# Edge rows projected during the first sort, and padded item tables, in a four-layer graph network on one core

## The chip, the cores and the metric

One core of a Trainium2 chip runs the whole program. The metric is the device time of one execution in microseconds. Before the change it is 3665.05 us, the median of three runs (3663.66 to 3669.73).

## The reference

Four graph layers run in turn over 3125 nodes with 64 features and 53,125 directed entries (25,000 edges both ways, and a loop at each node), each with a residual and a LayerNorm with relu ahead of it:

```python
h = relu(layernorm(x)); x = x + L0(h, edge_index, edge_attr_32, ...)   # sums, maxima, means of edge rows by source
h = relu(layernorm(x)); x = x + L1(h, edge_index, ...)                 # attention with 8 heads, softmax by destination
h = relu(layernorm(x)); x = x + L2(h, edge_attr_64, ..., src, dst)     # messages, mean by destination
h = relu(layernorm(x)); x = x + L3(h, edge_index, edge_weight, ...)    # signed propagation by source
```

The change touches two of them. In layer 1, `out = segment_sum(h[src] * alpha[:, :, None], dst)`, with `alpha` the softmax of the logits over the entries of a destination. In layer 2 the message of an entry is

```python
msg_in = concatenate([edge_emb, node_emb[senders], node_emb[receivers]], axis=-1)
h = silu(msg_in @ W1_msg + b1_msg)
```

so the product with `W1_msg` is a sum of three: the edge's 64 features by the first 64 rows of `W1_msg`, and one for each of the two nodes.

## The kernel before, in words

All is float32. The entries, with one row for each node, are padded to 128 x 440 and held in sorted order, partition by partition. Keys are sorted on chip: `sort_keys` is a bitonic sort of 128 x 512 keys, which DVE does along the rows (minimum and maximum, L324 and L325); for steps across partitions PE transposes four 128 x 128 blocks (L338), ACT copies them back (L345), and DVE goes on. In the first sort there are 14 such swaps. SP loads the keys, the nodes' x and zeroed tables there, and stores the sorted keys at the end.

Each layer then gathers one row for each sorted entry from DRAM. POOL does this with 440 indirect DMAs, each for 128 rows (one for each partition), in 10 blocks of 44 columns with two buffers: L626 for layer 0, L576 for layers 1, 2 and 3, L1044 for the edge rows of layer 2. The latter (`edge_gathers`) run on POOL while the other engines are in layer 1: a gathered block of rows of 66 words (64 edge features, the other node's number, one word more) is stored in sorted order in the DRAM tensor `rowsd` (L1035), from which layer 2 reads it block by block.

Layer 1's weighted sums (`layer1_sums`, pool l1a) go over 46 bodies of 14 items each; an item is one column of 128 entries. For each body SP fetches 14 columns of rows (`l1a_g`), DVE compares ranks (`place`, L1487) and multiplies by the softmax terms (`wt`, L1490), PE clears a bank with a zero product (L1472), multiplies the 14 items (L1474) and closes the bank (L1478), and DVE adds the bank to the sums (L1499). Two bodies stand in the loop, one for each buffer, and the first two are written out ahead of it. Where a product goes in the bank and which column it reads depends on the data: PE's sequencer loads 14 numbers for each of the two from the tables `item_slot` and `item_out` (both [1, 644] int32), with one load instruction each, by the helper `values` (its line is L1517).

Layer 2's gather (`layer2_gather`, pool l2g) takes each block of `rowsd` into `u`, from which POOL takes its indices (L566). PE transposes its 44 columns in groups of four (L1846), ACT copies the result (L1870), PE multiplies by the edge part of `W1_msg` (`wm`, L1854), and ACT copies the product into `proj` (L1873). DVE spreads the receivers' rows along the sorted entries by a scan (L1928), adds `proj` (L1933) and the gathered rows (L1936), ACT takes the silu (L1900), DVE sums by a second scan (L1940), and ACT packs the sums of a block (L1906), which SP stores. The last block is in three pieces of 22, 14 and 8 columns. In ACT's order the copies for block b + 1 stand in the midst of the work on block b.

The order on every engine is the order of the code; semaphores tie the engines together, and stages end with a meeting of engines, except where POOL runs ahead.

Of the kernel before, what the change touches and what calls it, by code (L numbers as in the profile page):

```python
# [43 lines left out]
ITEMS = IB * BODIES  # L44
R0 = 36
# [4 lines left out]
FLAT = TB + 1  # L50
LAST = ((0, 22), (22, 14), (36, 8))
# [29 lines left out]
def build(nc, a, out):  # L81
    top = ExitStack()
    with top:
# [27 lines left out]
        K.item_out = sb("item_out", [1, ITEMS], I32)  # L111
        K.body_w = sb("body_w", [1, BODIES], I32)
        K.item_slot = sb("item_slot", [1, ITEMS], I32)
# [9 lines left out]
        K.rowsd = dram("rowsd", (P, J, RE), I32)  # L123
        K.pairs = dram("pairs", (SORT_L,), I32)
# [6 lines left out]
        sort_keys(K, "s", K.a["nodess"], K.by_src.key, first=True)  # L131

        layer0_pass(K)
        layer0_finish(K)
# [94 lines left out]
def sort_keys(K, name, nodes, key, first=False, pairs=False, alone=False):  # L229
# [4 lines left out]
    with Phase(K, "sort" + name) as ph:  # L234
# [8 lines left out]
        loaded, consts, cleared, step, turned, swapped, done_, stored, blank, zeroed = ph.sems(  # L243
            "loaded", "consts", "cleared", "step", "turned", "swapped", "done", "stored", "blank", "zeroed")
        swaps = []

        with Step(nc, pool_ahead=not first) as block:
            @block.gpsimd
            def _(pool):
                if first:  # L250
                    nc.gpsimd.iota(K.cid[:, :], [[1, W]], base=KEY_ONE, channel_multiplier=W)
                    nc.gpsimd.memset(K.x[:, NT - 1, :], 0.0).then_inc(cleared, 1)
# [89 lines left out]
            def _(act):  # L342
                for m, (c, t, at) in enumerate(() if alone else swaps):
                    act.wait_ge(turned, m + 1)
                    nc.scalar.copy(t[:, :], turn_ps[m % 2][:, :]).then_inc(swapped, 1)  # L345

            @block.sync
            def _(sp):
# [4 lines left out]
                if first:  # L353
                    sp.dma_start(K.x[:, 0:NT - 1, :], K.a["x"][0:(NT - 1) * P, :].rearrange("(w p) d -> p w d", p=P)).then_inc(stored, 16)
# [12 lines left out]
                if first:  # L367
                    sp.wait_ge(zeroed, 64)

# [281 lines left out]
def layer0_sums(K, rows, gathered):  # L651
# [4 lines left out]
    with Phase(K, "l0s") as ph:  # L656
# [8 lines left out]
        with Step(nc, pool_ahead=True) as block:  # L665
            @block.sync
            def _(sp):
                for b in range(NBLK):
                    sp.wait_ge(packed, b + 1)
                    sp.dma_start(out[:, b * TB:(b + 1) * TB, :], sums[:, :, :]).then_inc(stored, 16)  # L670
                sp.wait_ge(stored, NBLK * 16)
# [140 lines left out]
def node_dense(K, name, feat, F, w1, hid, func, b1, w2, put, w1d=None, pool_ahead=False):  # L812
# [5 lines left out]
    with Phase(K, name) as ph:  # L818
# [6 lines left out]
        loaded, turned, moved, first, acted, second, used = ph.sems(  # L825
            "loaded", "turned", "moved", "first", "acted", "second", "used")
        two = w2 is not None
        nl = (w1 is not None) + 2 * two
# [197 lines left out]
def edge_gathers(K, ph, ring):  # L1026
# [3 lines left out]
    with Step(nc, meet=False) as block:  # L1030
        @block.gpsimd
        def _(pool):
# [4 lines left out]
            def gather(it, s, first):  # L1037
# [249 lines left out]
def layer1_items(K):  # L1287
# [4 lines left out]
    with Phase(K, "l1i") as ph:  # L1292
# [17 lines left out]
        with Step(nc, True) as block:  # L1310
# [9 lines left out]
            def _(dve):  # L1320
# [54 lines left out]
                v.tensor_copy(K.item_out[:, :], place[:, 0, :])  # L1375
# [4 lines left out]
                v.tensor_copy(K.item_slot[:, :], slot[:, :])  # L1380
# [52 lines left out]
def layer1_sums(K):  # L1433

    nc = K.nc
    with Phase(K, "l1a") as ph:
        g = ph.sb("g", [P, 2, IB, D + 1])
        place = ph.sb("place", [P, 2, IB, WIN])
# [6 lines left out]
        with Step(nc, True) as block:  # L1445
# [12 lines left out]
            def _(pe):  # L1458
                pe.wait_ge(zeroed, 1)

                def body(it, first):
                    for b in range(2):
                        n = it * 2 + b
                        slots = values(nc, K.item_slot[0:1, bass.ds(n * IB, IB)], mybir.EngineType.PE, IB - 1)
                        places = values(nc, K.item_out[0:1, bass.ds(n * IB, IB)], mybir.EngineType.PE, 512 + 6 * (D + 1))
# [17 lines left out]
            def _(dve):  # L1483
                v = nc.vector

                def weigh(n, b):
                    v.tensor_tensor(place[:, b], K.iot[:, 0:WIN].unsqueeze(1).to_broadcast([P, IB, WIN]),  # L1487
# [15 lines left out]
                v.memset(zero[:, :], 0.0)  # L1503
                v.drain().then_inc(zeroed, 1)
# [268 lines left out]
def layer2_gather(K, T):  # L1773

    nc = K.nc
    GRP = 4
    G = TB // GRP
    with Phase(K, "l2g") as ph:
# [5 lines left out]
        wm = ph.sb("wm", [D, D])  # L1784
        at = ph.sb("at", [D, 2, GRP * P])
        mix_banks = ph.ps("mix", (P, 6 * 512))
        proj = ph.sb("proj", [P, RING, TB, D])
# [541 lines left out]
```

## Time and profile before

| | |
|---|---|
| median of three runs | 3665.05 us |
| profiled execution's own time | 3665.63 us |
| its span in the trace | 3663.9 us |
| PE busy | 1098.6 us (30%) |
| DVE busy | 1376.8 us (38%) |
| ACT busy | 578.0 us (16%) |
| POOL busy | 2315.3 us (63%) |
| DMA moved | 225.39 MB, mean 62 GB/s |

A row of the page's groups gives line, engine, operation, what is written and read, the count, then busy time and the mean of one, then the idle time ahead of the group and what ended it. In the timeline a row gives start, duration, instruction, and in brackets the idle time ahead of it with its releaser; equal instructions in a row are one row with their count. A float32 product of one tile shows as two matmul instructions. In the stages of the trace the first sort ends at about 150 us, layer 0's gather runs from 156 to 770, layer 1's from 913 to 1480, layer 1's sums from 1650 to 2071, layer 2's gather from 2318 to 2876, and layer 3's from 3017 to 3575.

### The profile page before, as it was taken

How to read it: one execution, taken by the hardware profiler on the slowest of the kernel's cores; microseconds unless marked ns; L12 is line 12 of the kernel's file. 1: busy time of each engine (PE TensorE's matmuls, PEld its weight loads, DVE VectorE, ACT ScalarE, POOL GpSimd, SP SyncE). 2: the span in 40 equal slices, each digit the busy share in tenths (PEclk: the TensorE clock that was granted, in tenths of full speed). 3: DMA queues.
4: the chain of work that ended last, by engine and by line, in shares of the span. 5: the costliest groups of instructions: out<-in, count | busy, mean ns of one | idle time of the engine just before them, and what ended most of it. 6: DMA issues, size and time to landing. Idle time of an engine off the chain costs nothing. (4 is left out here: it accounts for less than half of the span.)

```text
span 3663.9 us, 19087 instructions
## 1 busy us (share of the span) xinstructions
PE 1098.6 (30%) x5260; PEld 894.1 (24%) x5261; DVE 1376.8 (38%) x1998; ACT 578.0 (16%) x589; POOL 2315.3 (63%) x2341
## 2 busy tenths in 40 slices
PE   0111200013000000247787785364565450000001
PEld 0111200012000000126676674353454330000001
DVE  7777741113840000363333312043243332435343
ACT  0000041111000000110000011244444331112110
POOL 0287877750777777376777760577777417777772
PEclk9999999997555555565555555555555555555555
DMA  3011121111355646213333221323323122222221
GB/s 39 8 21 14 16 81 46 46 46 22 48 57 59 65 54 61 29 25 108 89 90 105 67 62 31 69 84 116 116 84 115 60 34 69 68 84 80 73 85 35
DMA packets 203941, 225.39 MB, mean 62 GB/s; under 512 B 153023, under 2 KB 160544, under 8 KB 197609
## 3 DMA queue, kind: packets, MB, share of 16 engines
q0 software_dynamic: 74336, 117.21, 13.9%
q1 hardware_dynamic: 73066, 92.88, 8.5%
q10 hardware_dynamic: 56480, 14.64, 5.5%
q8 instruction: 20, 0.33, 0.0%
q14 instruction: 39, 0.32, 0.0%
HBM read 142.49 MB, written 82.10 MB: 61 GB/s over the span
## 5 line engine op out<-in xcount | busy, mean ns | idle before, releaser
L626 POOL DMA_INDIRECT l0g_rows<-in_rec_s,ents x440 | 482.8, 1097 | 283.4 <-DVEq L447 149.7
L1044 POOL DMA_INDIRECT ep_rows<-in_rec_d,ep_ring_idx x440 | 477.6, 1085 | 178.4 <-issue 131.0
L576 POOL DMA_INDIRECT l1g_rows<-tab,l1g_ring_idx x440 | 422.8, 961 | 139.3 <-issue 131.0
L576 POOL DMA_INDIRECT l2g_rows<-tab,l2g_ring_idx x440 | 415.8, 945 | 139.1 <-issue 131.0
L576 POOL DMA_INDIRECT l3g_rows<-tab,l3g_ring_idx x440 | 415.8, 945 | 139.2 <-issue 131.0
L1474 PE MATMUL l1a_pa<-l1a_g,l1a_wt 128*128 x1288 | 286.8, 419 | 0.0
L1474 PEld LDWEIGHTS l1a_pa<-l1a_g,l1a_wt 128*128 128x128 f32 x1288 | 278.2, 331 | 34.1 <-issue 34.1
L759 PE MATMUL colsums_nmp<-ident,colsums_nmb 128*64 128x128 f32 x4 | 1.4, 448 | 942.1 <-DVEq L777 942.1
L759 PEld LDWEIGHTS colsums_nmp<-ident,colsums_nmb 128*64 128x64 f32 x4 | 0.6, 206 | 942.6 <-DVEq L777 942.6
L1854 PE MATMUL l2g_pu<-l2g_wm,l2g_at 64*128 64x64 f32 x880 | 216.1, 424 | 5.5 <-ACT l2g_proj L1873 5.5
L1854 PEld LDWEIGHTS l2g_pu<-l2g_wm,l2g_at 64*128 64x128 f32 x880 | 195.8, 325 | 45.2 <-issue 45.2
L1846 PE MATMUL l2g_pt<-ident,l2g_u 128*66 128x128 f32 x440 | 117.1, 422 | 238.7 <-DMA l2g_u<-rowsd 125.6
L1155 DVE TENSOR_SCALAR entd<-eo_key 128x440 int32<-128x440 int32 x1 | 0.4, 390 | 443.9 <-DMA eo_key<-keyd 443.9
L1499 DVE TENSOR_TENSOR acc<-acc,l1a_pa 128x455 f32 x92 | 53.7, 625 | 245.5 <-PE l1a_pa L1478 245.5
L1926 DVE COPY l2g_mix<-l2g_q 128x64 f32<-128x64 f32 x12 | 2.7, 228 | 378.8 <-ACT l2g_mix L1896 378.8
L1391 PE MATMUL l1i_count<-l1i_cmp,l1i_ones 128*128 128x322 f32 x8 | 4.2, 697 | 457.7 <-DVEq L1347 457.7
L2234 DVE COPY l3g_filled<-l3g_q 128x65 f32<-128x65 f32 x10 | 2.3, 229 | 337.7 <-ACT l3g_filled L2212 337.7
L1846 PEld LDWEIGHTS l2g_pt<-ident,l2g_u 128*66 128x66 f32 x440 | 60.5, 163 | 263.3 <-issue 127.4
L1590 ACT COPY l1f_at<-l1f_pt 64x512 f32<-64x512 f32 x50 | 26.5, 578 | 558.6 <-PE l1f_pt L1570 558.6
L1391 PEld LDWEIGHTS l1i_count<-l1i_cmp,l1i_ones 128*128 128x128 f32 x8 | 2.5, 322 | 459.3 <-DVEq L1347 458.1
L1132 ACT COPY atp<-l1g_rows 128x704 f32 (+1 forms) x10 | 8.3, 828 | 571.8 <-DMA l1g_rows<-tab,l1g_ring_idx 571.8
L1490 DVE TENSOR_TENSOR l1a_wt<-l1a_place,item_ex 128x1792 f32<-128x1792 f32 x46 | 93.2, 2026 | 6.6
(529 smaller groups left out, 2797.3 us busy)
## 6 DMA issues: line engine op xcount, KB each, us to landing
l1a_g<-g SPq DMA_DIRECT2D x46, 455.0 KB, 3.3
rowsd<-ep_rows POOLq DMA_DIRECT2D x10, 1452.0 KB, 5.7
l2g_u<-rowsd SPq DMA_DIRECT2D x10, 1452.0 KB, 10.0
g<-l1g_rows ACTq DMA_DIRECT2D x10, 1430.0 KB, 22.3
sums<-l0s_sums SPq DMA_DIRECT2D x10, 1408.0 KB, 4.9
sums<-l3g_sums SPq DMA_DIRECT2D x10, 1408.0 KB, 4.9
sums<-l2o_sums SPq DMA_DIRECT2D x9, 1408.0 KB, 6.1
l0g_rows<-in_rec_s,ents POOLq DMA_INDIRECT x440, 2.4
```

The costliest lines, as they stand in the source:

```text
L576: nc.gpsimd.indirect_dma_start(out=ring.rows[:, s, j, :], out_offset=None, in_=table, in_offset=bass.IndirectOffsetOnAxis(ap=ring.idx[:, s ...
L626: nc.gpsimd.indirect_dma_start(out=rows[:, j, :], out_offset=None, in_=K.a["rec_s"], in_offset=bass.IndirectOffsetOnAxis(ap=K.by_src.ent[: ...
L1044: nc.gpsimd.indirect_dma_start(out=ring.rows[:, s, j, :], out_offset=None, in_=K.a["rec_d"], in_offset=bass.IndirectOffsetOnAxis(ap=ring.i ...
L1132: nc.scalar.copy(K.atp[:, block_cols(it, s), :], ring.rows[:, s, :, D + 1:D + 17]).then_inc(kept[s], 1)
L1391: lt = nc.tensor.matmul(count[i][:, 0:HI], ones[:, :], cmp[:, c, i * HI:(i + 1) * HI], start=(c == 0), stop=(c == 1))
L1474: nc.tensor.matmul(pa[b][:, bass.ds(places[u], D + 1)], wt[:, b, u].rearrange("p h s -> p (h s)"), g[:, b, bass.ds(slots[u], 1), :].rearra ...
L1490: v.tensor_tensor(wt[:, b], place[:, b].unsqueeze(2).to_broadcast([P, IB, H, WIN]), K.item_ex[:, :, bass.ds(n * IB, IB)].rearrange("p h i ...
L1499: last = v.tensor_tensor(sums, sums, pa[b][:, i * 512:i * 512 + SPAN], ALU.add)
L1590: nc.scalar.copy(at[:, w % 2, :, 4 * i:4 * i + 4, :], pt[w % 2][i][0:D, :].rearrange("c (m h s) -> c h m s", m=4, h=H)).then_inc(moved, 1)
L1846: lt = nc.tensor.transpose(pt[0:RE, k * P:(k + 1) * P], r[:, GRP * g + k, :], K.ident[:, :])
L1854: lt = nc.tensor.matmul(pu[:, k * D:(k + 1) * D], at[:, n % 2, k * P:(k + 1) * P], wm[:, :], start=True, stop=True)
L1926: v.tensor_copy(mix[:, :, 0], q[:, :])
```

## The change

1. The host gives two new inputs in place of `rec_d`: the edge features with features along the partitions (`edges_t`, 128 x 28,160, two columns of entries on the two halves of the partitions), and the other node's numbers (`others`). A new class `EdgeTable` works in the first sort: SP loads both, with the edge part of `W1_msg` twice on the diagonal of a 128 x 128 tile; PE multiplies in 55 units of four products; ACT copies each unit from PSUM into one of two stage buffers (rows of 66 words) and stores each full buffer (five units, 1320 KB) to the DRAM tensor `recp`. 20 units stand ahead of the first swap, and two or three behind each.
2. `edge_gathers` reads `recp`, with rows of the same width; so `rowsd` holds projected rows.
3. `layer2_gather` loses transposes, projections, their copies and `wm`; DVE adds the rows of `u` themselves. SP fetches a block of `u` ahead of the store that it followed before.
4. `item_out` and `item_slot` are [1, 46, 16]: 64 bytes for a body in place of 56.
5. In `layer1_sums` `place` lies in PSUM, with a copy of the ranks.
6. Semaphores that a stage doesn't use are no longer allocated.

```diff
-        K.item_out = sb("item_out", [1, ITEMS], I32)
+        K.item_out = sb("item_out", [1, BODIES, IBW], I32)
...
+        K.recp = dram("recp", (L, RE), I32)
...
+                if first:
+                    for i in range(AHEAD):
+                        edges.project(nc, pe, i)
                     pe.wait_ge(consts, 1)
...
                     last.then_inc(turned, 1)
+                    if first:
+                        for i in units_after(m):
+                            edges.project(nc, pe, i)
...
                     nc.scalar.copy(t[:, :], turn_ps[m % 2][:, :]).then_inc(swapped, 1)
+                    if first:
+                        for i in units_after(m):
+                            edges.keep(nc, act, i, K.recp)
...
+    def load(self, K, sp):
+        sp.dma_start(self.others[:, :], K.a["others"].rearrange("(p j) -> p j", p=P)).then_inc(self.listed, 16)
+        sp.wait_ge(self.blank, 2)
+        for i in range(2):
+            sp.dma_start(self.W[i * D:(i + 1) * D, i * D:(i + 1) * D], K.a["L2_gnn_W1_msg"][0:D, :]).then_inc(self.laid, 16)
+        cols = EB // 2 * P
+        for (b0, b1), landed in zip(LOADS, self.fetched):
+            sp.dma_start(self.at[:, b0:b1, :].rearrange("p b c -> p (b c)"), K.a["edges_t"][:, b0 * cols:b1 * cols]).then_inc(landed, 16)
+
+    def project(self, nc, pe, i):
+        b, r = i // 5, i % 5
...
+        if i >= 4:
+            pe.wait_ge(self.kept, i - 3)
+        for k in range(4):
+            c = r * 4 + k
+            last = nc.tensor.matmul(self.banks[i % 4][:, k * P:(k + 1) * P], self.at[:, b, c * P:(c + 1) * P], self.W[:, :],
+                                    start=True, stop=True)
+        last.then_inc(self.projected, 1)
+
+    def keep(self, nc, act, i, table):
...
+            if b >= STAGES:
+                act.wait_ge(self.stored[s], b // STAGES * 16)
...
+        act.wait_ge(self.projected, i + 1)
+        nc.scalar.copy(self.stage[:, s, r * 8:(r + 1) * 8, 0:D].bitcast(F32),
+                       self.banks[i % 4][:, :].rearrange("p (j d) -> p j d", d=D)).then_inc(self.kept, 1)
+        if r == 4:
+            act.wait_ge(self.kept, i + 1)
+            act.dma_start(table.rearrange("(p j) d -> p j d", p=P)[:, b * EB:(b + 1) * EB, :],
+                          self.stage[:, s]).then_inc(self.stored[s], 16)
+
+AHEAD = 20
+
+def units_after(m):
+    return range(AHEAD + (UNITS - AHEAD) * m // 14, AHEAD + (UNITS - AHEAD) * (m + 1) // 14)
...
-                        out=ring.rows[:, s, j, :], out_offset=None, in_=K.a["rec_d"],
+                        out=ring.rows[:, s, j, :], out_offset=None, in_=K.recp,
...
-        place = ph.sb("place", [P, 2, IB, WIN])
+        place = ph.ps("place", (P, 512))[:, 0:2 * IB * WIN].rearrange("p (b i w) -> p b i w", b=2, i=IB)
...
-                        slots = values(nc, K.item_slot[0:1, bass.ds(n * IB, IB)], mybir.EngineType.PE, IB - 1)
+                        slots = values(nc, K.item_slot[0:1, bass.ds(n, 1), 0:IB].rearrange("p b i -> p (b i)"), mybir.EngineType.PE, IB - 1)
...
-                    if ahead:
-                        copies(b + 1, range(0, 4))
                     act.wait_ge(mixed, i + 1)
                     nc.scalar.activation(mix[:, :, 1:], mix[:, :, 1:], ACT.Silu).then_inc(acted, 1)
-                    if ahead:
-                        copies(b + 1, range(4, G + 1))
...
-                    dve.wait_ge(projected, (b + 1) * G)
-                    v.tensor_tensor(by_entry(mix[:, :, 1:]), by_entry(mix[:, :, 1:]), proj[:, s, c0:c0 + n], ALU.add)
+                    dve.wait_ge(fetched[s], (b // RING + 1) * 16)
+                    v.tensor_tensor(by_entry(mix[:, :, 1:]), by_entry(mix[:, :, 1:]),
+                                    u[:, s, c0:c0 + n, 0:D].bitcast(F32), ALU.add)
```

PE's order at the start of the program, before the change (`sorts_turn` is the transposed block of a swap, `sets_hist` belongs to the next stage):

```order
L2299 ISA
L338 MATMUL sorts_turn<-ident,sorts_x 128x128 x56
L517 MATMUL sets_hist<-sets_zero 50x64
L518 UNCONDITIONAL_BRANCH
L518 ISA
L522 MATMUL sets_hist<-sets_one_lo,sets_one_hi 50x64 x44
```

and of the change (`sorts_proj` is a bank of the projection, `sorts_at` the loaded features):

```order
L2344 ISA
L434 MATMUL sorts_proj<-sorts_W,sorts_at 128x128 x80
L353 MATMUL sorts_turn<-ident,sorts_x 128x128 x4
L434 MATMUL sorts_proj<-sorts_W,sorts_at 128x128 x8
L353 MATMUL sorts_turn<-ident,sorts_x 128x128 x4
L434 MATMUL sorts_proj<-sorts_W,sorts_at 128x128 x12
L353 MATMUL sorts_turn<-ident,sorts_x 128x128 x4
```

The 56 transposes, which stood by themselves, now have 80 products ahead of them and 8 or 12 between two swaps.

ACT's order before, in layer 2's gather, from the mix copy of block 8 to that of the first piece of block 9:

```order
L1896 COPY l2g_mix<-l2g_rows 128x64x44
L1870 COPY l2g_at<-l2g_pt 64x512 x2
L1873 COPY l2g_proj<-l2g_pu 128x256
...
L1870 COPY l2g_at<-l2g_pt 64x512
L1873 COPY l2g_proj<-l2g_pu 128x256 x2
L1906 COPY l2o_sums<-l2g_mix 128x2816
...
L1896 COPY l2g_mix<-l2g_rows 128x64x22
```

and the same place of the change:

```order
L1944 COPY l2g_mix<-l2g_rows 128x64x44
L1946 ACTIVATE l2g_mix<-l2g_mix 128x64x44
L1950 COPY l2o_sums<-l2g_mix 128x2816
L1931 COPY l2g_keeps<-l2g_none 128x64
L1932 COPY l2g_afters<-l2g_none 128x64
L1933 COPY l2g_keeps<-keepd 128x64x22
L1934 COPY l2g_afters<-afterd 128x64x22
L1944 COPY l2g_mix<-l2g_rows 128x64x22
```

The copies of the projection (`l2g_at`, `l2g_proj`) between silu and pack of a block are gone.

## Rows read from the trace of the kernel before

**Rows 1.** The page's costliest groups: POOL's gather of layer 0
```profile
L626 POOL DMA_INDIRECT l0g_rows<-in_rec_s,ents x440 | 482.8, 1097 | 283.4 <-DVEq L447 149.7
```
**Rows 2.** Timeline of POOL: last store of edge rows, layer 2's first and last gathers
```profile
2194.38 0.57 POOL L1035 DMA_DIRECT2D rowsd<-ep_rows  x1 [1.14 <-DMA ep_rows<-in_rec_d,ep_ring_idx]
2284.67 1.01 POOL L1813 DMA_INDIRECT l2g_first<-tab,node0nd  x1 [89.72 <-POOLq L163]
...
2875.40 0.94 POOL L576 DMA_INDIRECT l2g_rows<-tab,l2g_ring_idx  x1 [0.30 <-issue]
```
**Rows 3.** Windows: busy PE, PEld, DVE, ACT, POOL, then clock, DMA share, GB/s
```profile
1608.00:1646.00 38.00, 37.45 (x128) 25.65 (x128) 11.07 (x4) 6.84 (x16) 28.35 (x31) 0.93 0.14 27
1650.00:2071.00 421.00, 331.48 (x1472) 289.73 (x1472) 160.50 (x179) 0.00 (x0) 301.83 (x290) 0.50 0.33 96
...
1809.70:1824.10 14.40, 14.40 (x64) 12.57 (x64) 3.59 (x4) 0.00 (x0) 11.05 (x12) 0.50 0.23 58
```
**Rows 4.** Waits of PE from 1640 to 2100: total, times, longest
```profile
PE l1a_pa L1472 <- issue: 84.5, 24, 6.8
```
**Rows 5.** Register loads of L1517, two bodies in turn: ns min/median/max, starts
```profile
L1517 PEldq TENSOR_LOAD <-item_slot x1: 3352/3352/3352, 1820.5 to 1820.5; - x1
...
L1517 PEldq TENSOR_LOAD <-item_out x1: 3351/3351/3351, 1824.0 to 1824.0; - x1
...
L1517 PEldq TENSOR_LOAD <-item_slot x1: 1337/1337/1337, 1831.6 to 1831.6; - x1
...
L1517 PEldq TENSOR_LOAD <-item_out x1: 1339/1339/1339, 1833.1 to 1833.1; - x1
```
**Rows 6.** Timeline of PE in layer 1's sums, a pair of bodies
```profile
1817.75 6.24 PE L1474 MATMUL l1a_pa<-l1a_g,l1a_wt 128*128 x28
...
1827.61 0.91 PE L1472 MATMUL l1a_pa<-l1a_zero 1*128 1x455 bf16 x2 [3.48 <-issue]
...
1845.50 0.91 PE L1472 MATMUL l1a_pa<-l1a_zero 1*128 1x455 bf16 x2 [3.50 <-issue]
```
**Rows 7.** Timeline of DVE in one of these bodies
```profile
1817.07 1.17 DVE L1499 TENSOR_TENSOR acc<-acc,l1a_pa 128x455 f32 x2 [10.11 <-PE l1a_pa L1478]
...
1818.98 2.02 DVE L1490 TENSOR_TENSOR l1a_wt<-l1a_place,item_ex 128x1792 f32<-128x1792 f32 x1
```
**Rows 8.** Timeline of POOL at the same time
```profile
1820.05 1.77 POOL L1044 DMA_INDIRECT ep_rows<-in_rec_d,ep_ring_idx  x1 [0.30 <-issue]
```
**Rows 9.** Timelines of DVE and ACT at layer 2's end
```profile
2849.05 0.23 DVE L1942 COPY st<-l2g_mix 128x64 f32<-128x64 f32 x1
...
2863.55 2.51 ACT L1906 COPY l2o_sums<-l2g_mix 128x2816 f32<-128x2816 f32 x1
...
2868.77 2.53 ACT L1896 COPY l2g_mix<-l2g_rows 128x1408 f32<-128x1408 f32 x1
```
**Rows 10.** Timeline of PE in the first sort: some of the 14 swaps
```profile
47.55 1.09 PE L338 MATMUL sorts_turn<-ident,sorts_x 128*128 128x128 f32 x4 [47.55 <-DVE sorts_x L308]
50.18 1.11 PE L338 MATMUL sorts_turn<-ident,sorts_x 128*128 128x128 f32 x4 [1.54 <-DVE sorts_x L325]
...
86.47 1.12 PE L338 MATMUL sorts_turn<-ident,sorts_x 128*128 128x128 f32 x4 [8.42 <-DVE sorts_x L308]
91.51 1.12 PE L338 MATMUL sorts_turn<-ident,sorts_x 128*128 128x128 f32 x4 [3.93 <-DVE sorts_x L325]
...
139.99 1.11 PE L338 MATMUL sorts_turn<-ident,sorts_x 128*128 128x128 f32 x4 [6.31 <-DVE sorts_x L325]
```
**Rows 11.** Timeline of PE in layer 2's tables: eight instructions of four products
```profile
2255.53 2.07 PE L866 MATMUL t2m_c<-t_W,t2m_ft 64*128 64x128 f32 x8
```
**Rows 12.** The page's DMA issues: KB each, us from issue to landing
```profile
rowsd<-ep_rows POOLq DMA_DIRECT2D x10, 1452.0 KB, 5.7
l2g_u<-rowsd SPq DMA_DIRECT2D x10, 1452.0 KB, 10.0
g<-l1g_rows ACTq DMA_DIRECT2D x10, 1430.0 KB, 22.3
```

More of the change, by code:

```diff
@@ L129, in build @@
         K.g1 = dram("g1", (P, J, D + 1))
-        sort_keys(K, "s", K.a["nodess"], K.by_src.key, first=True)
-        layer0_pass(K)
-        layer0_finish(K)
+        with Phase(K, "front") as K.front:
+            K.front.stage = K.front.sb("stage", [P, STAGES, EB, RE], I32)
+            sort_keys(K, "s", K.a["nodess"], K.by_src.key, first=True)
+            layer0_pass(K)
+            layer0_finish(K)
         with Phase(K, "ep") as ph:
@@ L353, in _ @@
                 if first:
+                    edges.load(K, sp)
                     sp.dma_start(K.x[:, 0:NT - 1, :], K.a["x"][0:(NT - 1) * P, :].rearrange("(w p) d -> p w d", p=P)).then_inc(stored, 16)
@@ L824, in node_dense @@
         pa, pb, pc = ([ph.ps(f"{n}{i}") for i in range(2)] for n in "abc")
-        loaded, turned, moved, first, acted, second, used = ph.sems(
-            "loaded", "turned", "moved", "first", "acted", "second", "used")
+        turned, moved, second, used = ph.sems("turned", "moved", "second", "used")
         two = w2 is not None
+        if two:
+            first, acted = ph.sems("first", "acted")
+        if two or w1 is not None:
+            loaded = ph.sem("loaded")
         nl = (w1 is not None) + 2 * two
@@ L1793, in layer2_gather @@
         q = ph.sb("q", [P, D])
-        pt = ph.ps("pt")
-        pu = ph.ps("pu")
-        loaded, blank, turned, moved, times, projected = ph.sems(
-            "loaded", "blank", "turned", "moved", "times", "projected")
+        blank = ph.sem("blank")
         got, spread, mixed, acted, scanned, packed, masked = ph.sems(
@@ L1832, in _ @@
-            @block.tensor
-            def _(pe):
-                pe.wait_ge(loaded, 16)
-                def body(it, first):
-                    for s in range(RING):
-                        pe.wait_ge(fetched[s], (it + 1) * 16)
-                        r = u[:, s].bitcast(F32)
-                        base = (it * RING + s) * G
-                        for g in range(G + 1):
-                            if g < G:
-                                if not first or s or g:
-                                    pe.wait_ge(moved, base + g)
-                                for k in range(GRP):
-                                    lt = nc.tensor.transpose(pt[0:RE, k * P:(k + 1) * P], r[:, GRP * g + k, :], K.ident[:, :])
-                                lt.then_inc(turned_all[s] if g == G - 1 else turned, 1)
-                            if g >= 1:
-                                n = g - 1
-                                pe.wait_ge(moved, base + n + 1)
-                                if not first or s or n:
-                                    pe.wait_ge(projected, base + n)
-                                for k in range(GRP):
-                                    lt = nc.tensor.matmul(pu[:, k * D:(k + 1) * D],
-                                                          at[:, n % 2, k * P:(k + 1) * P], wm[:, :], start=True, stop=True)
-                                lt.then_inc(times, 1)
-                rounds(pe, body)
@@ L1859, in _ @@
             @block.scalar
             def _(act):
-                def copies(b, groups):
-                    for g in groups:
-                        if g < G:
-                            if g < G - 1:
-                                act.wait_ge(turned, b * (G - 1) + g + 1)
-                            else:
-                                act.wait_ge(turned_all[b % RING], b // RING + 1)
-                            if b or g >= 2:
-                                act.wait_ge(times, b * G + max(g - 1, 0))
-                            nc.scalar.copy(at[:, g % 2, :], pt[0:D, :]).then_inc(moved, 1)
-                        if g >= 1:
-                            act.wait_ge(times, b * G + g)
-                            nc.scalar.copy(proj[:, b % RING, GRP * (g - 1):GRP * g, :],
-                                           pu[:, 0:GRP * D].rearrange("p (t d) -> p t d", d=D)).then_inc(projected, 1)
@@ L1887, in _ @@
                 masks(0)
-                copies(0, range(G + 1))
                 for i, (b, c0, n, landed, count) in enumerate(parts):
```

79 lines of the change are left out of this document (59 added, 20 removed).

## The prediction, written before the changed kernel ran

> **What bounds the kernel now.** Read the page's costliest groups first: POOL issues row gathers one after the other, 440 instructions for a layer: layer 0's at 1.1 us each [rows 1], layer 2's at 0.94 with 0.30 between two of them [rows 2]. POOL's own timeline then says which gathers are not on the path. The gather of edge rows issues its last store at 2194.38 and POOL is idle for 89.72 us until layer 2's tables are ready at 2284.67 [rows 2]. So from 1650 to 2285 the path runs through layer 1's sums and not through POOL. Before that, POOL's first gather has waited 149.7 us for the first sort [rows 1], so the sort is on the path too. The stages in order of time are: first sort, layer 0's gather, layer 1's gather, layer 1's chain on PE and DVE, layer 2's gather, its tail, layer 3.
>
> In layer 1's sums the windows view shows PE busy for 331.48 of 421 us at the granted clock 0.50, the lower level of 1.2 GHz [rows 3]. The waits view gives the missing part: PE's zeroing matmul waited 84.5 us in 24 places, and the releaser is "issue", so neither a tile nor a DMA [rows 4]. The view of the line that reads PE's registers shows what it is. A body's two loads of 14 words take 1340 and 1339 ns in one body and 3352 and 3351 ns in the next [rows 5]. PE's timeline shows the alternation: one gap of about 3.5 us for each pair of bodies, a pair being 17.89 us (1827.61 to 1845.50), with 14 products in 6.24 us in each body [rows 6]. The sequencer is 6.7 - 3.5 = 3.2 us ahead of PE, which covers a body's 2.7 us but not 6.7 us. Without the gap a body is (17.89 - 3.50) / 2 = 7.2 us.
>
> **The tables (layer 1's sums).** A body's 14 words start at 56 bytes times its number now; every second start is not a multiple of 16. After the change each starts at a multiple of 64. My reading of the alternation is that the start sets the load's time, so every body pays 1.34 twice, 2.7 us, which lies under those 7.2 us. The 22 gaps of 3.5 us go: 22 x 3.5 = 77. What is left of the 84.5 is two single waits, 7.5 together, which stay: they do not follow the alternation. Late next would be DVE: it adds 1.17, compares, and ends its weights 2.02 us from 1818.98, at 1821.00 [rows 7], 3.9 us behind the start of its adds at 1817.07, inside the 7.2 us of the other buffer's body. The moved compare (`place` in PSUM) would have to cost 3 us more to matter. The fetch of 455 KB is two bodies deep.
>
> **POOL beside it.** One gather in [rows 8] takes 1.77 us where it falls on DVE's two-operand multiply from SBUF; the same instruction takes 0.94 otherwise [rows 2]. 40 such stand in the stage, about 33 us. With one operand in PSUM, as DVE's adds in layer 2 have it beside gathers of 0.94, I expect these gone. The edge gather then ends some 33 us earlier, so the 89.72 us of slack stand against a loss of 77 and do not run out. Worth 0 on the path; if the stretch stays, still 0, with 12.7 us to spare.
>
> **Layer 2's end.** Nine blocks of projection copies leave ACT. Only the last shows: DVE has scanned block 8 at 2849.28, but ACT packs it at 2863.55, behind the copies for block 9, and the next piece's mix copy follows at 2868.77 [rows 9]. Afterwards the pack starts at about 2849.7, so 13.9 us earlier. The rest of the tail is ACT and DVE in turn, and moves with it, provided the rows are there: the mix copy of the 22-column piece would start at 2854.9 and that of the last at about 2885.6, and the last gather is issued at 2875.40 [rows 2] and lands a few microseconds behind it. So -13.9, carried through. For the blocks before, POOL's back-to-back issue sets the pace, and the transposes and projections that leave PE are worth 0 there. The removed load of the weight, first on SP's queue in this stage, and the earlier fetch are taken at 0; the bounds are a loss of 2 and a gain of 2.
>
> **The first sort.** This is what is added to the path. 55 units of four 128x128 matmuls go to PE, 20 of them ahead of the first swap, then 2 or 3 behind each. No row shows this shape in this place. Nearest is a group of the same four-product size: 8 instructions in 2.07 us at the low clock [rows 11]; the sums' 28 instructions in 6.24 give 1.8 for eight [rows 6]. I take 2.0; at the upper level it would be half, 1.0. The first data: 1280 KB, by the 5.7 us that 1452 KB take in [rows 12], land at about 9 us. 9 + 20 x 2.0 = 49 against the first swap at 47.55 [rows 10]: +1.5. Of the 13 intervals between swaps every second is short: 2.63 us (47.55 to 50.18) rising by 0.8 each to 5.04 (86.47 to 91.51), the fourth [rows 10]. Where a swap's 1.11 and two units make 5.1, the four are over by 2.5, 1.7, 0.9 and 0.1, together 5.2, and the long ones, with 8.42 idle and 1.1 of transposes, hold three units. Total 6.7; I take 6, since a unit may be a little under 2.0. With units of 1.0 it is 0, and if the busier PE also halves the transposes' 1.11 us, 14 swaps give back up to 7: bounds -7 and +8 as long as data and buffers are in time. A unit's copy on ACT has 512 elements a partition (2816 take 2.51 us in [rows 9]) and lies under PE's next unit. SP takes eight more DMAs ahead of x and the zeroed tables; layer 0's gather reads neither. POOL's two memsets fall in the 47 us before the first swap, which wait for DVE. The sort's key store is behind all of them on SP, at 149. Behind layer 0's sums SP now waits for the last of the stores, 600 us old by then: 0.
>
> **The sum.** 3665.6 (profiled execution's own time) - 77 - 13.9 + 6 = 3580.7. That execution is 0.6 above the median of three, so 3580. Its own range: the first sort from -7 to +8, layer 1's gain from 70 to 84.5, layer 2's from 12 to 16, which gives 3566 to 3594.
>
> **Rivals.** (a) *The loads are late.* l2g's fetch from DRAM takes 10.0 us for 1452 KB [rows 12]. At that pace, 145 KB a microsecond from about 4 us on, the first six blocks (7680 KB) have landed at about 57 and all eleven (14,080 KB) at about 101. Five units of 2.0 behind 57 put the first swap at 67, +19.5, and the fourth load adds the rest: +28 in all instead of 6, 3602. For it: the projected rows' stores share the engines. Against: l2g's fetch has gathers of small pieces beside it, and here there are none. 12%.
>
> (b) *The sums on PE get the higher clock.* In the stage ahead, 37.45 us of matmuls in 38 got a granted clock of 0.93 in the mean; here a stretch of 14.40 us, busy throughout, stayed at 0.50 [rows 3]. With gaps gone the busy stretch is much longer. If the clock rose, a body's 7.2 would fall to 4.1, where DVE binds, and the sums would save some 46 x 3 us more; but the edge gather then ends last: its last store is issued at 2194.38 [rows 2], lands some 6 to 7 us later, and all of it 33 earlier, at 2168, and the gain on layer 1 stops at about 2285 - 2168 = 117, less 2 for the hand-over: 3665 - 115 - 13.9 + 6 = 3542. The Trainium skill says in "TensorE: Matmul & The Clock Gate", Part 1, that the default state is throttled and that activity releases it; the stage ahead agrees with that and the 14.40 us here do not, so the sum goes by 0.50. 7%.
>
> (c) *The change doesn't do what it says.* If the loads' alternation is not the start of the words but, say, which of two registers' sets or loop halves they serve, all stays as it is in the sums: 3665 - 13.9 + 6 = 3657. For it: an odd body is also always the second of its loop's two. Against: the first two bodies, which stand ahead of the loop, have the same pair of times, and nothing else but the address differs. The Trainium skill, in "Runtime: NRT & Kernel Launch", "Instruction fetch mechanics", has about 200 ns per register for such a load; for 14 that is an estimate of 2.8 us whatever the address, and by it the change would leave the sums as they are. The rows' 1.34 and 3.35 for the same 14 words disagree with it, and they decide. 5%.
>
> (d) *Slower.* The stores of projected rows go out on ACT's queue with two buffers. If one takes x us, block b's copies wait for the store of b-2, PE's units wait for the copies, and the swap's copy stands behind them on ACT. The last swap is then at about 20 + 9x instead of 140 [rows 10], later by 9x - 120, against 91 gained elsewhere; it decides from x = 23.5, and a store of the same size from ACT's queue, `g`, takes 22.3 [rows 12]. At 26 us: 114 late, 3665 - 91 + 114 = 3688. Against: `g` is in pieces of 260 bytes, and rowsd, whose piece per partition is a whole block as here, lands in 5.7. 4%.
>
> **How the numbers follow.** Main 72%, (a) 12, (b) 7, (c) 5, (d) 4. 3580 is the main case. The range for 8 in 10 takes all of the main case and of (a), and part of the way to (b): 3545 to 3605. What a measurement of this kernel can tell from no change is 0.2%, 7.3 us. Main, (a) and (b) are faster by more; (c) at 3657 stands on that bound and is split; (d) is slower. Faster 0.93, same 0.03, slower 0.04.
>
> **What would show it.** In layer 1's sums: all loads at about 1.34 us, the wait "issue" of PE down to two places, the pair at 14.4 us, the granted clock still 0.50. Gathers of 0.94 throughout that stage, and POOL's idle time ahead of layer 2 smaller by 77 less 33, about 46 us. In layer 2's end the pack of block 8 directly behind its scan. In the first sort a swap at about 49 us, short intervals of 5.1 us, and layer 0's gather at about 163. Wrong would be: loads still alternating (c); PE waiting for the loads of edges (a) or ACT for a store (d); a clock of 1.00 in the sums (b).

## The result, and the profile after

The changed kernel takes 3567.14 us (median of 8 runs, 3563.79 to 3569.31) against 3665.64 for the kernel before (8 runs beside them): the ratio is 0.9729, 95% interval 0.9718 to 0.9740. The gain is 98.5 us where 85 were forecast. The profiled execution of the changed kernel is its shortest, 3562.19 us with a span of 3560.5, so the traces differ by 103.4.

The page's groups after, the gathers of layer 0 and of edge rows (columns as in [rows 1]):

```profile
L723 POOL DMA_INDIRECT l0g_rows<-in_rec_s,ents x440 | 481.9, 1095 | 284.3 <-DVEq L544 150.6
L1145 POOL DMA_INDIRECT ep_rows<-recp,ep_ring_idx x440 | 443.9, 1009 | 176.9 <-issue 131.0
```

POOL's first gather waited 150.6 us for the sort where it waited 149.7 in [rows 1], and starts at 157.7 where it started at 156.5: the whole projection costs the path 1.2 us in these two traces. Among the traces of the runs below it is 1.2 to 2.7 us on the same chip (first gather at 158.3 to 159.8 with the projection in the sort, at 157.1 and 157.2 without).

Layer 1's sums after: the waits of PE from 1640 to 2010, the register loads of all 46 bodies, and the window of the stage.

```profile
PE l1a_pa L1574 <- DVE acc L1601: 6.1, 3, 2.3
PE l1a_pa L1574 <- DMA l1a_g<-g: 4.8, 1, 4.8
PE l1a_pa L1574 <- issue: 0.7, 1, 0.7
```

```profile
L1620 PEldq TENSOR_LOAD <-item_slot x46: 1332/1339/3552, 1645.3 to 1973.5; - x46
L1620 PEldq TENSOR_LOAD <-item_out x46: 1327/1337/3677, 1646.9 to 1975.0; - x46
```

```profile
1646.00:1985.00 339.00, 328.54 (x1472) 288.08 (x1472) 164.03 (x183) 0.00 (x0) 233.13 (x255) 0.50 0.39 114
```

The 84.5 us of "issue" in [rows 4] are 0.7 us in one place. The median load is 1.34 us. A few loads are still long (up to 3.7), but nearly none of that shows. PE is busy for 328.54 of 339 us, and the granted clock is 0.50 as in [rows 3].

POOL ahead of layer 2, and DVE and ACT at layer 2's end (answering [rows 2] and [rows 9]):

```profile
2157.45 0.57 POOL L1136 DMA_DIRECT2D rowsd<-ep_rows  x1 [1.14 <-DMA ep_rows<-recp,ep_ring_idx]
2197.96 1.01 POOL L1907 DMA_INDIRECT l2g_first<-tab,node0nd  x1 [39.93 <-POOLq L172]
2231.13 0.26 POOL L663 COPY l2g_ring_idx<-l2g_u 128x44 int32<-128x44 int32 x1 [32.16 <-DMA l2g_u<-rowsd]
```

```profile
2761.47 0.23 DVE L1987 COPY st<-l2g_mix 128x64 f32<-128x64 f32 x1
```

```profile
2762.03 2.51 ACT L1950 COPY l2o_sums<-l2g_mix 128x2816 f32<-128x2816 f32 x1 [6.83 <-DVEq L1988]
...
2767.26 2.51 ACT L1944 COPY l2g_mix<-l2g_rows 128x1408 f32<-128x1408 f32 x1
```

The tables of layer 2 are ready 86.7 us earlier (2284.67 to 2197.96). The pack of block 8 starts 0.3 us behind DVE's copy of the scanned sums (2761.70 to 2762.03), in place of 14.3. The edge gather's last store is issued 36.9 us earlier (2194.38 to 2157.45), and POOL still idles for 39.93 us, not 89.72.

The first sort, PE's timeline (answering [rows 10]), and ACT's longest wait up to 160 us:

```profile
8.93 15.12 PE L434 MATMUL sorts_proj<-sorts_W,sorts_at 128*128 128x128 f32 x112 [8.93 <-DMA sorts_at<-in_edges_t]
39.37 7.23 PE L434 MATMUL sorts_proj<-sorts_W,sorts_at 128*128 128x128 f32 x40 [15.32 <-ACT front_stage L449]
49.39 1.16 PE L434 MATMUL sorts_proj<-sorts_W,sorts_at 128*128 128x128 f32 x8 [2.80 <-ACT front_stage L449]
50.39 0.60 PE L353 MATMUL sorts_turn<-ident,sorts_x 128*128 128x128 f32 x4
50.82 1.95 PE L434 MATMUL sorts_proj<-sorts_W,sorts_at 128*128 128x128 f32 x16
53.22 0.66 PE L353 MATMUL sorts_turn<-ident,sorts_x 128*128 128x128 f32 x4 [0.45 <-DVE sorts_x L338]
...
62.29 1.11 PE L353 MATMUL sorts_turn<-ident,sorts_x 128*128 128x128 f32 x4 [5.74 <-DVE sorts_x L321]
```

```profile
ACT front_stage L447 <- DMA recp<-front_stage: 24.1, 2, 17.5
```

Two things stand here that the forecast had otherwise. The units are quick: 112 instructions, 14 units, in 15.12 us are 1.08 us each, not 2.0; the next five take 1.45 each. And PE stood for 15.32 and 2.80 us, because ACT waited for stores of `recp` that went beside the loads. The one paid for the other: the first swap is at 50.39 and not at 47.55 [rows 10], 2.8 us late, and the short intervals are 2.83 us and little over what they were.

The last swap is only 0.9 us late (140.91, was 139.99). Five of the long intervals are shorter than before, for instance 9.07 us from 53.22 to 62.29, where the kernel before has 9.53 from 50.18 to

```profile
59.71 1.11 PE L338 MATMUL sorts_turn<-ident,sorts_x 128*128 128x128 f32 x4 [8.42 <-DVE sorts_x L308]
```

Each of the five stands behind a swap whose four transposes took 0.60 or 0.66 us in place of 1.11. Behind the swap at 123.95, which took 1.12 us, the interval is 9.53 as before. Together the five give back 2.3 us.

From the trace of before to that of after the path loses: first sort +1.2 (first gather at 157.7, was 156.5); from there to the sums -2.7; the sums -85.3; the rest up to layer 2's last gather -0.9; its tail -13.9; layer 2's finish -1.9. The -2.7, -0.9 and -1.9 are no part of the change as far as the traces tell. The first is the distance from the first gather to PE's first product of the sums, 1493.8 us before and 1491.1 after. It lies between 1491 and 1495.5 in nine of the ten traces below; in the tenth, with the shifted tables, it is 1498, as PE there waits for its first register loads. The second, from the end of the sums to layer 2's last gather, is 803.7 before and 802.9 after, and 803 to 807 in the six traces below in which POOL isn't late for layer 2 and the first fetch is not moved. The third, layer 2's finish, is 108.2 before and 106.2 after, and 106 to 111 below. So 5.5 of the 103.4 us are spread, and the medians' 98.5 is the better figure for the change.

### The profile page after: what moved, and what is told of

Its sections match the earlier page's. It is cut to its first block and busy times, and to the rows that moved or that the text cites. A ratio compares the mean times of both kernels' runs of the same rounds, so it can differ in the third digit from the quotient of the medians.

```text
span 3560.5 us, 16871 instructions
## 1 busy us (share of the span) xinstructions
PE 835.4 (23%) x4380; PEld 700.5 (20%) x4381; DVE 1378.4 (39%) x1999; ACT 509.7 (14%) x435; POOL 2279.6 (64%) x2343
## 5 line engine op out<-in xcount | busy, mean ns | idle before, releaser
L723 POOL DMA_INDIRECT l0g_rows<-in_rec_s,ents x440 | 481.9, 1095 | 284.3 <-DVEq L544 150.6
L1145 POOL DMA_INDIRECT ep_rows<-recp,ep_ring_idx x440 | 443.9, 1009 | 176.9 <-issue 131.0
L1601 DVE TENSOR_TENSOR acc<-acc,l1a_pa 128x455 f32 x92 | 53.7, 625 | 159.8 <-PE l1a_pa L1580 159.8
L1681 PE MATMUL l1f_po<-l1f_W,l1f_at 64*128 64x64 f32 x400 | 89.9, 415 | 0.0
```

Of the source, the lines that this page charges most:

```text
L723: nc.gpsimd.indirect_dma_start(out=rows[:, j, :], out_offset=None, in_=K.a["rec_s"], in_offset=bass.IndirectOffsetOnAxis(ap=K.by_src.ent[: ...
L1145: nc.gpsimd.indirect_dma_start(out=ring.rows[:, s, j, :], out_offset=None, in_=K.recp, in_offset=bass.IndirectOffsetOnAxis(ap=ring.idx[:, ...
L1601: last = v.tensor_tensor(sums, sums, pa[b][:, i * 512:i * 512 + SPAN], ALU.add)
L1681: lt = nc.tensor.matmul(po[u % 2][:, 0:D], at[:, u % 2, h].rearrange("c m s -> c (m s)"), W[:, h * D:(h + 1) * D], start=(h == 0), stop=(h ...
```

## Experiments

Each run was timed beside the kernel before on its own chip, and is told by the ratio to it, since that kernel took 3662.7 to 3672.5 on these chips. The changed kernel's ratio is 0.9729.

**The tables alone taken back.** `IBW = 14` in the changed kernel.

> The changed kernel with the item tables at 14 words a body again (56 bytes), all else kept. Theory A (a load of 14 words takes 1.34 us where its start is a multiple of 16 bytes, 3.35 us where it is not): loads alternate again, 22 gaps of 3.5 us and the single waits come back in layer 1's sums, +77 to +86 us, so about 3567 + 80 = 3647. Rival B (the loads went faster because `place` left SBUF and POOL's gathers are no longer stretched beside them, not by the padding): loads stay at 1.34, time stays at 3567.

Measured: 3658.63 against 3669.16, ratio 0.997 (0.996 to 0.998), so 88 us of the 98.5 are gone again, a little over the 77 to 86 expected. PE's wait in the sums, and one of its two loads:

```profile
PE l1a_pa L1574 <- issue: 80.7, 22, 6.3
```

```profile
L1620 PEldq TENSOR_LOAD <-item_out x46: 1333/2350/6183, 1649.5 to 2067.0; - x46
```

Theory A holds, and B falls: `place` is in PSUM here, and the loads are slow again in every second body (the median of 46 lies halfway between the two times).

**The same pitch, another start.**

```diff
-                v.tensor_copy(K.item_out[:, :, 0:IB], ...)
+                v.tensor_copy(K.item_out[:, :, 2:2 + IB], ...)
...
-    K.item_out[0:1, bass.ds(n, 1), 0:IB]
+    K.item_out[0:1, bass.ds(n, 1), 2:2 + IB]
```

and so for `item_slot`.

> The changed kernel with the tables' pitch kept at 64 bytes and each body's 14 words two words (8 bytes) further on, so that every start is 8 over a multiple of 16. Theory A: every load 3.35 us. Beside its loads PE's sequencer needed (17.89 - 2 x 1.34 - 2 x 3.35) / 2 = 4.25 us a body before, so a body takes 6.7 + 4.25 = 10.95 us on the sequencer against 7.2 on PE, 46 x 10.95 = 504 us in the sums instead of 335: about +170, 3567 + 170 = 3737. Rival C (what counts is the 64-byte pitch, or that the words stay in one 64-byte line, which they do here): loads stay at 1.34 and the time at 3567.

Measured: 3756.36, ratio 1.0237 (1.0220 to 1.0254): 186 us over the changed kernel. The loads, and PE's timeline of one body:

```profile
L1620 PEldq TENSOR_LOAD <-item_slot x46: 3330/3338/5910, 1650.8 to 2156.7; - x46
L1620 PEldq TENSOR_LOAD <-item_out x46: 3330/3342/6355, 1654.4 to 2162.8; - x46
```

```profile
1769.66 0.94 PE L1574 MATMUL l1a_pa<-l1a_zero 1*128 1x455 bf16 x2 [3.94 <-issue]
...
1780.36 0.92 PE L1574 MATMUL l1a_pa<-l1a_zero 1*128 1x455 bf16 x2 [3.46 <-issue]
```

The median load takes 3.34 us and the shortest 3.33; none takes 1.34. This body is 10.70 us and the one before it 11.16, in the mean 10.93, where 10.95 had been worked out from [rows 6]. The time is 16 us over what was expected all the same: six of PE's gaps in the stage are 5.3 to 8.3 us long, where the others are 3.2 to 4.0, and loads of up to 6.4 us stand among those above. It is the start, not the pitch of 64 bytes or the line the words lie in: with the same padding and a wrong start the kernel is slower than before the change.

**Which starts.** `IBW = 15`.

> The changed kernel with the tables at 15 words (60 bytes) a body: starts are 0, 12, 8 and 4 over a multiple of 16 in turn. Theory A (only a multiple of 16 is fast): one load in four at 1.34 us, three at 3.35 whatever the remainder; four bodies take 6.9 + 3 x 10.95 = 39.8 us on PE's sequencer, 46 bodies 457 us in place of 335: about +125, 3690. Rival E (a multiple of 8 or 4 has its own time between the two, or an odd word is worse): three different times in the three slow bodies.

Measured: 3700.54, one run, against a median of 3672.45 for the kernel before. Four bodies in turn, their starts 0, 12, 8 and 4 over a multiple of 16 (the first row holds the first two):

```profile
L1620 PEldq TENSOR_LOAD <-item_slot x2: 1343/2344/3345, 1691.6 to 1698.4; - x2
...
L1620 PEldq TENSOR_LOAD <-item_slot x1: 3336/3336/3336, 1709.5 to 1709.5; - x1
...
L1620 PEldq TENSOR_LOAD <-item_slot x1: 3332/3332/3332, 1720.3 to 1720.3; - x1
```

One in four is quick, and the three others cost the same whatever is left over. E falls.

**What a quick load does.** PE's loads take `K.item_slot[0:1, bass.ds(n, 1), :]`, all 16 words; the two last are zeros and unused.

> The changed kernel with each of PE's loads taking all 16 words of a body (two of them unused zeros) in place of 14. Theory F (from an aligned start a load goes four words at a time and the rest one by one: 14 words are 3 fours and 2 single ones, five steps of 268 ns = 1.34; unaligned it is 14 steps of 239 = 3.35): 16 words are four steps, 1.07 us, less than 14 words took. Rival G (time by the number of registers): 16/14 x 1.34 = 1.53. The whole time stays at 3567 in both, since PE's 7.2 us a body bind.

Measured: 3570.27, one run, against 3672.45 before.

```profile
L1622 PEldq TENSOR_LOAD <-item_slot x46: 1102/1106/1824, 1650.0 to 1972.8; - x46
L1622 PEldq TENSOR_LOAD <-item_out x46: 1099/1104/3458, 1651.4 to 1974.1; - x46
```

16 words take 1.11 us, less than the 1.34 of 14. That fits four words a step (four steps of 276 ns; five of 268 for 14 words; 14 steps of 239 from a wrong start), and not a price for each register: G's 1.53 falls. Only these two lengths were run, so the step of four is what fits and no more. As PE binds, the time does not move.

**The padding alone, in the kernel before.**

> The kernel before with the padding of the two tables alone: 16 words a body, `place` in SBUF, projection in layer 2. Theory A: all loads 1.34, layer 1's sums 85 us shorter. POOL's edge gather then ends last by a little: its last store is issued at 2194.4 and lands at about 2201, where the tables would be ready at 2284.7 - 85 = 2199.7; so layer 2 starts at about 2203 and the time is 3665.6 - 82 = 3584. Rival D (the edge gather slows as it shares a shorter stage): it ends later than 2201 and layer 2 starts with it, time 3590 to 3620. Rival B: loads alternate still, 3665.

Measured: 3605.04, ratio 0.9828 (0.9811 to 0.9844): 63 us, not 82. The sums are as short as in the changed kernel (1649.1 to 1982.8). What binds is POOL, and the timeline says by how much:

```profile
2201.88 0.57 POOL L1036 DMA_DIRECT2D rowsd<-ep_rows  x1 [1.22 <-DMA ep_rows<-in_rec_d,ep_ring_idx]
2218.89 1.01 POOL L1814 DMA_INDIRECT l2g_first<-tab,node0nd  x1 [16.44 <-POOLq L164]
```

The time lies in rival D's range. D's own cause, the later end of the edge gather, accounts for 7.5 of the 19 us missing (2201.88 against 2194.38 in [rows 2]). Most of the rest is the hand-over: from that store to layer 2's first gather it is 16.44 us, not the 7 of a landing that I had counted.

**`place` back in SBUF, all else changed.**

> The changed kernel with `place` and the ranks in SBUF as before. Theory: some 40 of POOL's gathers in layer 1's sums take 1.8 us instead of 0.94 again, the edge gather ends some 33 us later, POOL's idle time ahead of layer 2's first gather falls from 39.9 to about 7 us, and the time stays at 3567 within 3, since there is still slack. Rival: the stretched gathers hold something else back (the last store binds, or the fetches for the sums), 3575 or more.

Measured: 3585.45, ratio 0.9778 (0.9760 to 0.9795): 18 us slower than the changed kernel. The theory of no effect falls. The page's group of the edge gather, POOL's timeline behind it, and the one instruction of POOL's queue that the page's busy time leaves out:

```profile
L1145 POOL DMA_INDIRECT ep_rows<-recp,ep_ring_idx x440 | 486.0, 1104 | 179.0 <-issue 131.0
```

```profile
2204.28 0.57 POOL L1136 DMA_DIRECT2D rowsd<-ep_rows  x1 [1.28 <-DMA ep_rows<-recp,ep_ring_idx]
2221.19 1.01 POOL L1905 DMA_INDIRECT l2g_first<-tab,node0nd  x1 [16.34 <-POOLq L172]
```

```profile
L192 POOLq DRAIN  x1: 7493/7493/7493, 2211.2 to 2211.2; - x1
```

POOL's 440 gathers take 486.0 us in place of 443.9, and the last store is issued at 2204.28, not 2157.45. The longest gather during the sums takes 2.75 us, where with `place` in PSUM none takes over 0.99. Then the store lands (2211.2), and POOL drains at the stage's end for 7.49 us before it meets the others. With `place` in SBUF the edge gather is what layer 2 waits for. So the move to PSUM, which looked like nothing, is worth 18 us beside the padding. The Trainium skill says in "SBUF — State Buffer", "SBUF: two separate sides", that a DVE operation with two inputs from SBUF holds a port pair for the whole instruction against a GpSimd operation that reads SBUF. The rows agree: the gather of [rows 8] that meets the multiply takes 1.77 us and ends 0.8 us behind it, and 42 us of such time leave POOL when one operand of the multiply moves to PSUM. The ranks, an operand of the compare, moved with it; what each of the two is worth was not run.

**The projection alone taken back.** The kernel before with padded tables and `place` in PSUM.

> The kernel before with the padded tables and `place` in PSUM, and with the projection left in layer 2. Theory: layer 1's sums and the start of layer 2 are as in the changed kernel, layer 2's tail pays the projection copies again (+13.9), the first sort is as it was (-1 to -2): 12 to 13 us over the changed kernel, ratio to the kernel before about 0.976, 3579 on a chip where that takes 3667. Rival: the moved projection is worth nothing in sum (what layer 2 gains is lost in the sort): 0.973, 3567.

Measured: 3587.52, ratio 0.977 (0.9753 to 0.9787), against 0.9729: the moved projection is worth 15 us, to some 7 either way. Scan and pack of block 8, by DVE's and ACT's timelines:

```profile
2764.58 0.23 DVE L1945 COPY st<-l2g_mix 128x64 f32<-128x64 f32 x1
```

```profile
2779.08 2.51 ACT L1909 COPY l2o_sums<-l2g_mix 128x2816 f32<-128x2816 f32 x1
```

The pack is 14.3 us behind the scan again. With the two runs above, the parts are told apart: padding 63, `place` in PSUM 21 beside it (0.9828 less 0.977; 18 by the run with `place` back in SBUF), projection 15. By the intervals each is known to some 6 to 9 us.

**The last load of edge features held back.**

```diff
         for (b0, b1), landed in zip(LOADS, self.fetched):
+            if b1 == NEB:
+                sp.wait_ge(self.stored[1], 16)
```

> The changed kernel with the last of the four loads of edge features (6400 KB) held back on SP until the second block's store has landed. Theory: in the changed kernel PE stood 15.3 and 2.8 us before the first swap because ACT waited for stores of `recp` that shared the DMA engines with the loads (their busy share 1.0); without the last load beside them the stores land sooner, the first swap is at 47.5 to 48.5 in place of 50.4, layer 0's gather at about 155.5 in place of 157.7, the time 1 to 3 us shorter. Rival H (the stores are slow by themselves): ACT's wait of 17.5 us and the swap at 50.4 stay. Rival I: the held load becomes late for its own units (it then lands some 30 us later), and swaps after the first wait for data: 3570 to 3590.

Measured: 3572.01, ratio 0.9728 (0.9710 to 0.9747), no change. PE's timeline around the first swaps:

```profile
29.90 8.44 PE L436 MATMUL sorts_proj<-sorts_W,sorts_at 128*128 128x128 f32 x48 [6.88 <-ACT front_stage L451]
47.89 1.09 PE L353 MATMUL sorts_turn<-ident,sorts_x 128*128 128x128 f32 x4 [9.55 <-DVE sorts_x L321]
48.77 3.62 PE L436 MATMUL sorts_proj<-sorts_W,sorts_at 128*128 128x128 f32 x16
52.19 0.96 PE L353 MATMUL sorts_turn<-ident,sorts_x 128*128 128x128 f32 x4
```

The stores did wait for the loads: PE's wait of 15.32 is 6.88, and the first swap is at 47.89. But PE then idles for 9.55 us, and the two units behind the swap take 3.62 us where they took 1.95. The second swap is at 52.19, 1.0 earlier in place of 2.5. Then the third is at 63.24, 1.0 later than in the changed kernel, as ACT waits ahead of the second swap's copy:

```profile
53.76 0.27 ACT L449 COPY front_stage<-sorts_others 128x40 int32<-128x40 int32 x1 [4.15 <-DMA recp<-front_stage]
```

This is a wait for a store of `recp` again, and the held load is under way in that time. So part of the stop has only moved, from ahead of the first swap to behind it, and the sort ends no sooner. H falls (ACT's longest wait is 9.06 us and not 17.5), and so does I as it was put, since no swap waits for the load itself. The expected 1 to 3 us did not come.

**Layer 2's first fetch ahead of its queue, a version that beats both kernels.** POOL's wait of some 32 us for `u` (32.16 in the changed kernel) stands on the path in both kernels. In the changed one SP issues that fetch behind twelve small loads and the `share` store.

```diff
+        with Step(nc, meet=False) as block:
+            @block.sync
+            def _(sp):
+                sp.dma_start(u[:, 0], K.rowsd[:, 0:TB, :]).then_inc(fetched[0], 16)
         layer3_weights(K, scratch)
         layer2_weights(K, T)
```

> The changed kernel with SP's first fetch of layer 2's stored rows (`u`, 1452 KB) issued ahead of the small weights and of the `share` store (3200 pieces of 4 bytes), which stand before it on SP. Theory: POOL's wait of 32.2 us for that fetch at layer 2's start is the queue ahead of it (issued at 2209.4, 22.5 us to landing); issued at 2197 and alone it lands in 6 to 10, POOL's first gather starts at about 2207 in place of 2232, and since POOL then issues back to back all that follows moves: 3567 - 24 = 3543, ratio 0.966. Rival: what is moved ahead only makes the weights late, and ACT's masks or DVE's scan of the first block bind: 3555 to 3567.

Measured: 3540.89, ratio 0.9659 (0.9636 to 0.9681). SP issues the fetch at 2203.34, ahead of POOL's first gather, where the changed kernel issued it at 2209.41, 11.4 us behind that gather. The wait is gone but for 4.81 us:

```profile
2204.02 1.01 POOL L1912 DMA_INDIRECT l2g_first<-tab,node0nd  x1 [42.12 <-POOLq L172]
2209.84 0.25 POOL L663 COPY l2g_ring_idx<-l2g_u 128x44 int32<-128x44 int32 x1 [4.81 <-DMA l2g_u<-rowsd]
```

Twelve small loads and the `share` store were passed at once, so the run does not tell what each of them had cost.

**The same with other units between the swaps.** `units_after` gives one unit behind a swap that has a short interval after it and four behind the others; the last load is held back.

> As the one before, with the last load of edge features held back until the second block's store and with one unit behind each swap that has a short interval after it and four behind the others (35 in all as before). Theory: a short interval then holds one unit of at most 2 us beside 1.1 us of transposes, under 3.45, so the swaps no longer wait; the first sort costs at most 0.5 us over the kernel before (the changed kernel's cost is 1.2 in the traces, up to 2.5 on other chips), so 1 to 2 us under the run beside this one, which is about what can be told: ratio 0.9655. Rival: four units behind the other swaps put ACT's copy of the next swap late, no gain.

Measured: 3541.91, ratio 0.9666 (0.9643 to 0.9689): no gain over the run beside it. POOL's first gather starts at 158.6 us in both traces. The short intervals are those of the kernel before (2.63 and 3.45 us for the first two), as the theory had it. But the third swap stands 12.43 us behind the second, where it was 9.53: ACT waited ahead of the second swap's copy, as in the run with the load held back.

```profile
53.90 0.27 ACT L449 COPY front_stage<-sorts_others 128x40 int32<-128x40 int32 x1 [4.36 <-DMA recp<-front_stage]
```

What the placing of the units is worth without the held load was not run and stays open.

## Why the prediction was right, and where it was not

- *The tables.* The step was right in kind: the start of the words sets the load, 16 bytes is the multiple, and the gaps go. Its size was not: 77 was forecast and 85.3 came, mainly because the two single waits, 7.5 us, were to stay. They went too. The trace offers a reason, which no run tested by itself: a body's loads of 2.7 us and 4.25 of other work, which the shifted tables bear out (10.93 less two loads of 3.34), are 6.9 us on the sequencer, under the 7.2 of PE, so that it gains on PE in each body and a long load of 3.6 is taken from that lead; before, every second body used the lead up.
- *POOL beside it, "worth 0 on the path; if the stretch stays, still 0, with 12.7 us to spare".* The first half came true (idle time still 39.9), the second is wrong by 18 us. The step that failed is the slack. 89.72 us of idle time in [rows 2] was read as slack to the full, but 16.4 of it is the hand-over: the store's landing, 7.49 us of drain, and the meeting. So there were 73 us to lose, against 85. Beside the shorter sums the gathers also took longer than before, 486.0 against the 477.6 us of the kernel before. The changed kernel did not pay for this error only because the move to PSUM was part of it.
- *Layer 2's end.* 13.9 forecast, 13.9 in the trace (from 87.6 earlier at the last gather to 101.5 at the next stage's first).
- *The first sort.* +6 forecast, +1.2 in the traces of before and after. The term that was mis-sized is the unit, 2.0 us; it measured 1.08 in the first 14, 1.45 in the next five, and between swaps 0.9 to 1.8. The first data came when forecast (8.93 us). The step that let 20 units follow them without a stop failed: 18 us of stops came, by the mechanism of rivals (a) and (d) together (stores that ACT waits for, beside the loads). 20 units and stops are 41.6 us, where 40 was forecast for the units alone. That the two errors nearly cancel is luck. The short intervals, forecast to cost 5.2, cost 0.4, and the quick transposes gave back 2.3. The main case had 0 for these; its bounds had up to 7. (SP takes seven more DMAs there, not eight; nothing hangs on it.)
- *The rivals.* (b) is refuted for this stage: hardly a gap in 339 us, and the clock stayed at 0.50. The same holds of the rule in the Trainium skill's "TensorE: Matmul & The Clock Gate", Part 1, that activity releases the throttle: the sums here did not show it; in the first sort some swaps' transposes fell to 0.60 us once the units stood between them. (c) falls with the shifted tables, and with it the skill's 200 ns per register in "Runtime: NRT & Kernel Launch", "Instruction fetch mechanics", as a price whatever the address: 239 from a wrong start is near it, 96 (1.34 us for 14) from a right one is not.
- *The time.* 3580 forecast, 3567 measured. By the traces, 8 of the 13 between are the sums and 5 the sort. The main case's own range doesn't follow from its bounds: taken together they give 3557 to 3591, not 3566 to 3594. The measured time lies in both.

## What to carry to other kernels

A wait whose releaser is "issue" is the sequencer's own work: look at its register loads by body, and start each table row that it loads on a multiple of 16 bytes, and try a word count that is a multiple of four (16 words were quicker to load than 14). Idle time of an engine off the path is slack only after what the hand-over takes (landing, drain, meeting) is subtracted; and when the stage beside it gets shorter, that engine's own work can get longer. A fetch on which the next stage starts belongs ahead of small loads and many-piece stores in its queue.

## What the runs showed of the hardware that was not expected

- A register load from a start off the multiple of 16 bytes takes 3.34 us for 14 words with a remainder of 4, 8 or 12 alike; from a multiple, 14 words take 1.34 and 16 take 1.11.
- POOL's drain at the end of the stage of the edge gathers takes 7.49 us, in the traces before and after the change alike.
- The clock column says 1.00 for the first sort of the kernel before, but its transposes take 1.11 us for four there, as long as the slow ones of the changed kernel; the quick ones take 0.60 to 0.66. So 1.00 ahead of the first recorded change of the clock was no proof of the higher level. Layer 0's gather shows it too: the column says 1.00 there before and 0.50 after, and PE is busy for 68.5 us in both. The windows of the first sort before and after:

```profile
0.00:150.00 150.00, 15.57 (x56) 10.01 (x57) 113.95 (x304) 9.50 (x15) 5.80 (x13) 1.00 0.20 24
```

```profile
47.00:60.00 13.00, 6.72 (x56) 6.34 (x56) 6.63 (x18) 6.73 (x14) 0.00 (x0) 1.00 1.03 318
60.00:150.00 90.00, 49.07 (x288) 46.81 (x288) 66.26 (x174) 25.57 (x48) 0.00 (x0) 0.75 0.43 121
```
